# Head mixing without the rotation of queries and keys, with queries, score sums and mixed heads left in PSUM

**Profiler page.** The page is one execution under the profiler, slowest core; times in us unless marked ns, Lnnn a source line. Parts: engine busy times, 40 slices in busy tenths (PEclk is TensorE's granted clock), DMA queues, the critical chain, the costliest instruction groups (busy, mean ns, idle before and its releaser), DMA issues. The chain is left out here.

```text
span 2473.8 us, 39683 instructions
## 1 busy us (share of the span) xinstructions
PE 1779.9 (72%) x10236; PEld 979.0 (40%) x10236; DVE 1473.9 (60%) x2831; ACT 975.3 (39%) x2201; POOL 860.2 (35%) x860
## 2 busy tenths in 40 slices
PE   3391489989998998999349089997545454559998
PEld 3281145545554554555338034443212221224443
DVE  4021256656665665666402156664999999956666
ACT  1150146556664665656025044443111111124444
POOL 2404513323332332323230510111867777721110
PEclk9996579999999998999569589998555555569999
DMA  5123642442424334243512300001000000010000
GB/s 164 53 68 83 148 87 54 92 89 45 79 54 80 68 77 79 54 79 66 139 53 66 104 20 17 8 17 51 0 26 13 13 13 13 8 45 17 17 17 13
DMA packets 169333, 135.40 MB, mean 55 GB/s; under 512 B 15281, under 2 KB 162156, under 8 KB 167116
## 3 DMA queue, kind: packets, MB, share of 16 engines
q1 hardware_dynamic: 165080, 125.01, 22.0%
q0 software_dynamic: 4096, 8.40, 1.2%
HBM read 75.13 MB, written 57.41 MB: 54 GB/s over the span
## 5 line engine op out<-in xcount | busy, mean ns | idle before, releaser
L1540 DVE TENSOR_REDUCE s_row_max<-s_s_psum 128x1 f32<-128x384 f32 (+3 forms) x735 | 453.3, 639 | 223.0 <-PE s_s_psum L1345 212.3
L1469 ACT ACTIVATE s_prob<-s_sT_psum 128x512 f32<-128x512 f32 (+3 forms) x1040 | 398.4, 444 | 231.1 <-PE s_sT_psum L1359 223.2
L1343 PE MATMUL s_s_psum<-s_ks,s_qs 96*128 96x128 bf16 (+3 forms) x1070 | 293.5, 307 | 32.1 <-DMA s_ks<-s_stack 13.5
L1357 PE MATMUL s_sT_psum<-s_qs,s_ks 99*128 99x512 bf16 (+3 forms) x1040 | 293.0, 305 | 32.4 <-issue 25.2
L1359 PE MATMUL s_sT_psum<-causal_k,ident 128*128 128x128 bf16 x1040 | 221.3, 221 | 0.0
L1345 PE MATMUL s_s_psum<-causal_q,ident 128*128 128x128 bf16 x1070 | 212.3, 224 | 0.0
L194 POOL TENSOR_TENSOR s_var_eps<-s_mean_var,eps 128x4 f32<-128x4 f32 x37 | 7.4, 200 | 577.3 <-DVE s_mean_var L187 577.3
L1745 POOL TENSOR_TENSOR s_weighted<-s_prob,s_raw 128x2048 f32<-128x2048 f32 x33 | 180.3, 5465 | 66.8 <-ACT s_prob L1811 66.8
L1371 PE MATMUL s_pv_psum<-s_prob,s_va 128*32 128x512 f32 (+3 forms) x2072 | 197.0, 446 | 0.0
L1343 PEld LDWEIGHTS s_s_psum<-s_ks,s_qs 96*128 96x128 bf16 x1070 | 104.8, 99 | 193.7 <-issue 162.3
L743 PE MATMUL s_u_psum<-s_xT,s_w_up 128*128 128x512 f32 x328 | 170.6, 602 | 3.2 <-DVE s_gated L919 3.2
(11 more groups left out here) (201 smaller groups left out, 3374.1 us busy)
## 6 DMA issues: line engine op xcount, KB each, us to landing
s_stack<-s_parts SPq DMA_DIRECT2D x80, 192.0 KB, 2.8
s_qs<-s_stack SPq DMA_DIRECT2D x40, 384.0 KB, 9.5
s_ks<-s_stack SPq DMA_DIRECT2D x40, 384.0 KB, 10.9
s_stack<-s_parts SPq DMA_DIRECT2D x80, 128.0 KB, 2.8
s_x_in<-x_after SPq DMA_DIRECT2D x38, 256.0 KB, 2.9
s_w<-in_L_ffn_w SPq DMA_DIRECT2D x32, 256.0 KB
x_after<-s_x_out SPq DMA_DIRECT2D x24, 256.0 KB, 3.1
s_xs<-sorted_x SPq DMA_DIRECT2D x46, 128.0 KB, 2.1
```

The lines of the kernel that those rows point to most:

```text
L1343: last = mm(out, qs[0:ROWS, par, c, pair, hp, qt * P:(qt + 1) * P], ks[0:ROWS, par, c, pair, 0:W], start=True, stop=True)
L1357: last = mm(out, ks[0:ROWS + 3, par, c, pair, kt * P:(kt + 1) * P], qs[0:ROWS + 3, par, c, pair, hp, q0:T], start=True, stop=True)
L1469: nc.scalar.activation(prob[:, (4 * kt + i) % 8, q0:T], sT_psum[:, i, q0:T], ACT.Exp, scale=SCALE)\
L1540: nc.vector.tensor_reduce(row_max[:, g % 2, 4 * qt + heads[0]:4 * qt + heads[-1] + 1], scores, AX.X, ALU.max)\
```

**Timings so far.**

| | before |
|---|---|
| time, median of 3 runs | 2477.7 us (2471.3 to 2483.0) |
| span of the profiled execution | 2473.8 us |
| granted TensorE clock, mean | 0.831 |
| busy PE / VectorE (DVE) / ScalarE (ACT) / GpSimd (POOL) | 1779.9 / 1473.9 / 975.3 / 860.2 us |

**Computes.**

```python
def apply_rope(x):
    ...
    t = jnp.arange(T, dtype=jnp.float32)
    freqs = t[:, None] * inv_freq[None, :]
    ...
    x1, x2 = jnp.split(x, 2, axis=-1)
    return jnp.concatenate([x1 * cos_f - x2 * sin_f, x1 * sin_f + x2 * cos_f], axis=-1)
B, T, D = x.shape
H, Dh = (N_HEADS, HEAD_DIM)          # 16, 8
q = x @ Wq + bq
kv_latent = x @ Wdown + bdown
kv = kv_latent @ Wup + bup
...
k, v = jnp.split(kv, 2, axis=-1)
q = apply_rope(q)
k = apply_rope(k)
att = jnp.einsum('bthd,btgd->bthg', q, k) / jnp.sqrt(jnp.float32(Dh))
att = jax.nn.softmax(att, axis=-1)
out = jnp.einsum('bthg,btgd->bthd', att, v)
return out.reshape(B, T, D) @ Wout + bout
```

**Modification.** The rotation is left out on both sides of the product, with its table, its two GpSimd operations and the swapped copies of the weights. The queries stay in PSUM, beside keys and values; only keys and values are copied to SBUF. The score sums and the mixed heads are written to PSUM. Since the queries' buffer is now read by VectorE, a projection waits for the product of two tiles earlier.

```diff
-    QW, KW = 2 * W, 3 * W
+    KW = 2 * W
...
-        rope = sb("rope", [P, J, 4 * W], F32)
...
-        raw = sb("raw", [P, J, QW + KW], F32)
-        turned = sb("turned", [P, 2, 4 * W], F32)
-        rotated = sb("rotated", [P, 2, 2 * W], F32)
+        kv = sb("kv", [P, J, KW], F32)
...
-        q_psum = ps("q_psum", [P, 2, T], F32)
-        kv_psum = ps("kv_psum", [P, 2, T], F32)
+        qkv_psum = ps("qkv_psum", [P, 2, T], F32)
+        mix_psum = ps("mix_psum", [P, T], F32)
+        scores = mix_psum[:, 0:H * H].rearrange("p (h g) -> p h g", h=H)
+        mixed = mix_psum[:, H * H:H * H + W]
...
-                        rotate(n + 3, (j + 3) % J)
...
-                st.wait_weights(pool)
-                rotate(0, 0)
-                rotate(1, 1)
                 weigh(0, 0)
-                rotate(2, 2)
...
-                    pe.wait_ge(raw_ready, n + 1)
-                    mm(q_psum[:, k, 0:QW], xT[:, par, own], w_q[:, :], start=True, stop=False)
-                    mm(q_psum[:, k, 0:QW], ones_row[:, :], b_q[:, :], start=False, stop=True)
-                    mm(kv_psum[:, k, 0:KW], latent[:, par, own], w_kv[:, :], start=True, stop=True).then_inc(projected, 1)
+                    pe.wait_ge(kv_ready, n + 1)
+                    if not first:
+                        pe.wait_ge(score_step, 3 * (n - 2) + 1)
+                        pe.sem_inc(st.tick, 1)
+                    mm(qkv_psum[:, k, 0:W], xT[:, par, own], w_q[:, :], start=True, stop=False)
+                    mm(qkv_psum[:, k, 0:W], ones_row[:, :], b_q[:, :], start=False, stop=True)
+                    mm(qkv_psum[:, k, W:W + KW], latent[:, par, own], w_kv[:, :], start=True, stop=True).then_inc(projected, 1)
...
-                    nc.scalar.activation(raw[:, j, 0:QW], q_psum[:, k, 0:QW], ACT.Copy)
-                    nc.scalar.activation(raw[:, j, QW:QW + KW], kv_psum[:, k, 0:KW], ACT.Copy).then_inc(raw_ready, 1)
+                    nc.scalar.activation(kv[:, j, :], qkv_psum[:, k, W:W + KW], ACT.Copy).then_inc(kv_ready, 1)
...
-                    dve.wait_ge(rotated_ready, n + 1)
+                    k = j % 2
+                    dve.wait_ge(kv_ready, n + 3)
                     score.start(n)
-                    q = rotated[:, k, 0:W].rearrange("p (h o d) -> p h o d", h=H, o=1).broadcast_to([P, H, H, DH])
-                    key = rotated[:, k, W:2 * W].rearrange("p (o g d) -> p o g d", o=1, d=DH).broadcast_to([P, H, H, DH])
+                    q = qkv_psum[:, k, 0:W].rearrange("p (h o d) -> p h o d", h=H, o=1).broadcast_to([P, H, H, DH])
+                    key = kv[:, j, 0:W].rearrange("p (o g d) -> p o g d", o=1, d=DH).broadcast_to([P, H, H, DH])
...
-                    score.after(nc.vector.tensor_reduce(scores[:, :, :].rearrange("p h g -> p (h g)"),
+                    score.after(nc.vector.tensor_reduce(mix_psum[:, 0:H * H],
...
-                                            mixed[:, :].rearrange("p (h d) -> p h d", d=DH), along(inv_total[:, :], DH),
+                                            mixed.rearrange("p (h d) -> p h d", d=DH), along(inv_total[:, :], DH),
```

More of the change, by code:

```diff
@@ L1640, in head_mixing_stage @@
         sb, ps, sem, misc, xT, NB = st.sb, st.ps, st.sem, st.misc, st.xT, st.NB
-        w_q = sb("w_q", [P, QW], F32)
+        w_q = sb("w_q", [P, W], F32)
         w_kv = sb("w_kv", [R + 1, KW], F32)
@@ L1644, in head_mixing_stage @@
         w_o = sb("w_o", [P, D], F32)
-        b_q = sb("b_q", [1, QW], F32)
+        b_q = sb("b_q", [1, W], F32)
         ones_row = sb("ones_row", [1, P], F32)
@@ L1648, in head_mixing_stage @@
         b_out = sb("b_out", [1, D], F32)
-        rope = sb("rope", [P, J, 4 * W], F32)
         latent = sb("latent", [R + 1, 2, T], F32)
-        raw = sb("raw", [P, J, QW + KW], F32)
-        turned = sb("turned", [P, 2, 4 * W], F32)
-        rotated = sb("rotated", [P, 2, 2 * W], F32)
+        kv = sb("kv", [P, J, KW], F32)
         products = sb("products", [P, H * H * DH], F32)
-        scores = sb("scores", [P, H, H], F32)
         top = sb("top", [P, H], F32)
@@ L1661, in head_mixing_stage @@
         inv_total = sb("inv_total", [P, H], F32)
-        mixed = sb("mixed", [P, W], F32)
         heads_out = sb("heads_out", [P, 2, W], F32)
         headsT = sb("headsT", [P, 2, P], F32)
-        q_psum = ps("q_psum", [P, 2, T], F32)
-        kv_psum = ps("kv_psum", [P, 2, T], F32)
+        qkv_psum = ps("qkv_psum", [P, 2, T], F32)
+        mix_psum = ps("mix_psum", [P, T], F32)
+        scores = mix_psum[:, 0:H * H].rearrange("p (h g) -> p h g", h=H)
+        mixed = mix_psum[:, H * H:H * H + W]
         latent_psum = ps("latent_psum", [P, T], F32)
@@ L1674, in head_mixing_stage @@
         projected = sem("projected")
-        raw_ready = sem("raw_ready")
-        turned_ready = sem("turned_ready")
-        rotated_ready = sem("rotated_ready")
+        kv_ready = sem("kv_ready")
         score_step = sem("score_step")
@@ L1698, in _ @@
                     st.load_early(sp, to, w[k])
-                for to, k in ((rope[:, :, :], "rope"), (w_o[:, :], "Wo"), (b_out[:, :], "bout")):
+                for to, k in ((w_o[:, :], "Wo"), (b_out[:, :], "bout")):
                     st.load_weight(sp, to, w[k])
@@ L1727, in _ @@
                 tt = nc.gpsimd.tensor_tensor
[L1729 to L1737, removed]
                 def weigh(n, j):
@@ L1743, in weigh @@
                     p_ = prob[:, k].rearrange("p (h o g) -> p h o g", h=H, o=1).broadcast_to([P, H, DH, H])
-                    v_ = raw[:, j, 4 * W:5 * W].rearrange("p (o g d) -> p o d g", o=1, d=DH).broadcast_to([P, H, DH, H])
+                    v_ = kv[:, j, W:2 * W].rearrange("p (o g d) -> p o d g", o=1, d=DH).broadcast_to([P, H, DH, H])
                     tt(weighted[:, k].rearrange("p (h d g) -> p h d g", h=H, d=DH), p_, v_, ALU.mult)\
@@ L1766, in _, with project @@
                 mm = nc.tensor.matmul
-                def project(n, k, b, par, j):
+                def project(n, k, b, par, j, first=False):
                     own = slice(j * P, (j + 1) * P)
@@ L1802, in _ @@
                 for n in range(3):
-                    project(n, n % 2, 0, 0, n)
+                    project(n, n % 2, 0, 0, n, first=n < 2)
                 st.wait_weights(pe)
@@ L1816, in store_latent, with store_kv @@
                         .then_inc(latent_ready, 1)
-                def store_raw(n, j):
+                def store_kv(n, j):
                     k = j % 2
                     act.wait_ge(projected, n + 1)
-                    nc.scalar.activation(raw[:, j, 0:QW], q_psum[:, k, 0:QW], ACT.Copy)
-                    nc.scalar.activation(raw[:, j, QW:QW + KW], kv_psum[:, k, 0:KW], ACT.Copy).then_inc(raw_ready, 1)
+                    nc.scalar.activation(kv[:, j, :], qkv_psum[:, k, W:W + KW], ACT.Copy).then_inc(kv_ready, 1)
                 def store_heads(n, k):
@@ L1834, in body @@
                         act.sem_inc(st.tick, 1)
-                        store_raw(n + 3, (j + 3) % J)
+                        store_kv(n + 3, (j + 3) % J)
                         store_heads(n, j % 2)
@@ L1839, in body @@
                         exps(n + 2, j % 2)
-                act.sem_inc(raw_ready, 2)
+                act.sem_inc(kv_ready, 2)
                 st.norm_store(act, 0, 0)
@@ L1844, in _ @@
                 store_latent(0, 0)
-                store_raw(0, 0)
-                store_raw(1, 1)
-                store_raw(2, 2)
+                store_kv(0, 0)
+                store_kv(1, 1)
+                store_kv(2, 2)
                 exps(0, 0)
@@ L1855, in _, with compare @@
                 mix = Chain(dve, mix_step, 3)
-                def compare(n, k):
-                    dve.wait_ge(rotated_ready, n + 1)
+                def compare(n, j):
+                    k = j % 2
+                    dve.wait_ge(kv_ready, n + 3)
                     score.start(n)
-                    q = rotated[:, k, 0:W].rearrange("p (h o d) -> p h o d", h=H, o=1).broadcast_to([P, H, H, DH])
-                    key = rotated[:, k, W:2 * W].rearrange("p (o g d) -> p o g d", o=1, d=DH).broadcast_to([P, H, H, DH])
+                    q = qkv_psum[:, k, 0:W].rearrange("p (h o d) -> p h o d", h=H, o=1).broadcast_to([P, H, H, DH])
+                    key = kv[:, j, 0:W].rearrange("p (o g d) -> p o g d", o=1, d=DH).broadcast_to([P, H, H, DH])
                     score.after(nc.vector.tensor_tensor(products[:, :].rearrange("p (h g d) -> p h g d", h=H, g=H), q, key,
                                                         ALU.mult))
-                    score.after(nc.vector.tensor_reduce(scores[:, :, :].rearrange("p h g -> p (h g)"),
+                    score.after(nc.vector.tensor_reduce(mix_psum[:, 0:H * H],
                                                         products[:, :].rearrange("p (x d) -> p x d", d=DH), AX.X, ALU.add))
-                    score.after(nc.vector.tensor_reduce(top[:, :], scores[:, :, :], AX.X, ALU.max))
```

(10 more changed lines are left out.)

**Estimate beforehand.** VectorE was taken to set the head-mixing stage's pace, partly waiting for GpSimd. 4.4 us a tile over 32 tiles gives 140 us: 2477.7 - 140 + 4 - 6 = 2336 us, range 2315 to 2364.

**Effect.** The edit saved 5.5% of the run time.

The kernel takes 2338.8 us after the change (median of 4 runs, 2337.8 to 2340.4), against 2476.2 us before (median of 4 runs, 2471.3 to 2483.0). The ratio is 0.9446, with an interval from 0.943 to 0.9461: 137 us less.

A forecast was written before the change was run, and what follows sets the result against it.

The forecast's parts named there:

- part of its busy time as waiting: Head-mixing stage: VectorE never stands idle in a plain tile of 12.5 us, but part of that is not work.
- The exclusion: VectorE and GpSimd operations with two SBUF inputs exclude each other; if PSUM inputs do not escape, about 2443 us.
- 2.2 us for the product: VectorE's 128x2048 product, one input in PSUM: from 4.435 us in the mean to 2.2, 2.23 us a tile.
- 0.28 for heads_out: VectorE's 128x128 product into heads_out, one input in PSUM: from 2.439 us to 0.28, 2.16 us a tile.
- The strongest way to no gain: PSUM operands at half speed: product stays near 4.4 us, some 2492 us in all; chance of slower 0.03.
- The shorter start: Start of the kernel: without the rotation's table and the first rotations, an estimated 6 us less.
- A new wait of VectorE: Normalisation plus weighing nearly as long as VectorE's shorter first tile: about 0.5 us in each of 8 batches, 4 us.

**Why the prediction was right.**

**The cause.** The change made the kernel faster by 137 us (2476.2 to 2338.8, ratio 0.9446, interval 0.943 to 0.9461) because two VectorE operations of each tile no longer wait for GpSimd's operations: the product of queries and keys (128x2048, "the product" below), and the 128x128 product that divides the mixed heads (heads_out). With the rotation left out but all operands in SBUF the kernel took 2449.2 us, 29 us less than the kernel before, which took 2478.3 us beside it; the place of the operands is worth the rest, 110.6 us of the stage (434.5 against 323.9). With the rotation's two GpSimd operations put back beside the operands in PSUM, on constant data that nothing reads, it took 2341.5 us: GpSimd's work as such cost 2 us of the stage.

**What bounds the stage.** The prediction read VectorE as the engine that sets the pace, and part of its busy time as waiting. That held: VectorE's busy time fell by 136.7 us though it executes as many instructions as before, and the stage by 139.3 us.

**The exclusion.** The prediction read from two durations that operations with two SBUF inputs on VectorE and GpSimd's operations keep each other out: heads_out took 3.00 us and ended just after GpSimd's 128x2048 multiply with the values. With only the mixed heads put back into SBUF, heads_out took 2.99 us again in a plain tile (one ahead of which GpSimd did not normalise the next batch, as it does once in four tiles), while the product beside it, with its queries in PSUM, stayed at 2.28. With only the queries back in SBUF it was the other way round: 0.29 and 4.80 us. The Trainium skill, "SBUF — State Buffer", section "Who interferes with whom", says that a VectorE instruction with two SBUF inputs contends with a GpSimd instruction that reads SBUF, by an exclusive lock on the ports that the two share, and that outside the two-port modes one with at most one SBUF input does not. The traces agree: 2.99 us with two SBUF inputs against 0.291 with one for heads_out, 7.48 against 2.28 for the product after a normalisation.

**PSUM at full speed.** The prediction's 2.2 us for the product came from its duration less its wait, its 0.28 for heads_out from a 128x128 addition with one PSUM input; measured 2.28 and 0.291. The strongest way to no gain, PSUM operands at half speed, did not happen: the product takes 2.28 us with its queries in PSUM, and it took 2.29 at the start of the stage in the kernel before, with both inputs in SBUF and no wait; the reduction of its result takes 2.295 us into PSUM and took 2.286 into SBUF. The Trainium skill, "VectorE: DVE Perf Modes", section "The perf-mode tier table", gives an fp32 tensor_tensor of 2048 elements the same mode in SBUF and in PSUM, and for SBUF a time of 2293 ns. The trace agrees: 2.29 us in SBUF, and 2.28 with one input in PSUM.

**The sizes.** The sum came within 3 us of the time, 2336 forecast and 2338.8 measured, but partly by luck, because its errors cancel. The product was to give 2.23 us in each of 32 tiles, 71 us: it gave 63.1, since the mean that was used, of the stretch from 1795 to 2110 us, leaves out the first tiles of the stage, where the product took 2.29 us twice and 3.13 after the first normalisation, in place of the 7.50 of later ones, and since it takes 2.28 now, not 2.2. heads_out gave 70.3 for 69. The subtraction of the maximum gave 4.6 us that were not forecast: it too had two SBUF inputs, and twice in the first tiles it took 2.7 us in place of 0.42, ending 0.3 us after GpSimd's multiply. The shorter start, without the table and the first rotations, was put at 6 us; VectorE's wait ahead of its first product shrank by 3.8 (15.1 to 11.3). A new wait of VectorE for GpSimd's multiply in the tile after a normalisation was put at 4 us; VectorE idled 1.4 us ahead of the sum of the exponentials, of which the profile puts down 0.7 to that multiply.

**The interplay.** With the mixed heads alone back in SBUF the kernel took 2407.5 us, with the queries alone 2415.7: 67.2 and 73.6 us of the stage, 140.8 together, where both (and the score sums) cost 110.6. In a plain tile heads_out and the product wait for the same event, the end of GpSimd's multiply: such a tile takes 8.78 us in the changed kernel, 11.5 with the mixed heads in SBUF, 10.8 to 11.3 with the queries, and 11.5 with both. In the tile after a normalisation it is the other way: 8.98, 9.27 and 11.02 us, but 14.47 with both, more than the sum: with the queries alone the product starts ahead of the multiply, while with both, heads_out, itself waiting, holds it back until the multiply has started. Seen from the kernel with everything in SBUF, moving either the mixed heads or the queries to PSUM, with the score sums, frees 37.0 or 43.4 us, moving both 110.6. The score sums were not put back alone; the 4.6 us above are all that the trace of the kernel before shows for them.

**What to carry to other kernels.**

A VectorE operation far longer than its size, ending just after a GpSimd operation does, is probably waiting, though the profile counts it as busy; look for an instance of the same shape that did not wait (here 0.29 us against 3.00) before looking for less work. Where one of its two inputs could be left or written in PSUM, the wait went here without moving any work. The full gain came only when all such operations that wait for the same GpSimd instruction had moved; with one of them left, 67 to 74 of 111 us remained. Shortening GpSimd's side gained little here, 29 of the stage's 139 us, as the longest of its operations still stood where VectorE's fall.

**What was not expected of the hardware.**

In the two cases below the engine that started first went first, though the two starts lie only 0.4 and 0.1 us apart. With only the queries in SBUF, the product after a normalisation started 0.4 us ahead of GpSimd's multiply (1797.13 against 1797.52), waited out the end of the normalisation, took 2.58 us, and the multiply 7.47. With everything in SBUF, heads_out, ahead of the product, waited as well; the product came 0.11 us behind the multiply (1797.54 against 1797.43) and took 7.48 us, the multiply 5.45. So the same product takes 2.6 or 7.5 us by a shift of half a microsecond. What it gains by going first is in part lost again: the late multiply holds the next tile back by 1.87 us.

A reduction has one input and ran beside GpSimd's multiply without any loss: in the changed kernel the reduction of the product takes 2.29 us after a normalisation, where it lies wholly inside the multiply, and 2.29 us in a plain tile, where the multiply ends 0.4 us after it starts.
